# Static paddings and tables, split gate and up products, and half the loads of sums issued by ScalarE

**Profiler page.** The page is one execution under the profiler, slowest core; times in us unless marked ns, Lnnn a source line. Parts: engine busy times, 40 slices in busy tenths (PEclk is TensorE's granted clock), DMA queues, the critical chain, the costliest instruction groups (busy, mean ns, idle before and its releaser), DMA issues.

```text
span 2285.5 us, 75638 instructions
## 1 busy us (share of the span) xinstructions
PE 2059.3 (90%) x20273; PEld 1413.5 (62%) x20274; DVE 1484.3 (65%) x4326; ACT 1433.2 (63%) x3495; POOL 1453.4 (64%) x2196
## 2 busy tenths in 40 slices
PE   3789999999999999999999999999986999989997
PEld 3455666666566666666666666666554876776786
DVE  3567777787777777777777777777752443333343
ACT  2566777777677777777777777777752444444453
POOL 4346777667666777676767776767654554555565
PEclk8899999999999999999999999999996999999999
DMA  4666666666666666666666666666625787767675
GB/s 132 178 207 196 180 191 191 185 180 189 184 183 189 182 192 189 184 187 189 189 185 186 189 186 190 179 194 193 175 74 186 232 244 216 225 191 206 204 236 168
DMA packets 606363, 431.77 MB, mean 189 GB/s; under 512 B 438163, under 2 KB 550938, under 8 KB 605728
## 3 DMA queue, kind: packets, MB, share of 16 engines
q1 hardware_dynamic: 567456, 338.51, 54.0%
q0 software_dynamic: 33024, 86.57, 10.4%
q10 hardware_dynamic: 5760, 5.29, 0.7%
HBM read 234.59 MB, written 197.72 MB: 189 GB/s over the span
## 4 chain that ended last, share of the span: by engine, by line
PE 45%; issue 17%; DVE 14%; SPq 14%; DMA 3%; ACT 3%; POOL 3%; DVEq 1%; another core or an unknown queue 1%; POOLq 0%; ACTq 0%
PE mx_ps L496 10%; PE o_ps L529 7%; DVE mx L946 6%; PE o_ps L540 5%; PE ms_ps L557 4%; SPq L470 4%; SPq L460 4%; SPq L334 4%; PE ms_ps L578 3%; PE ms_ps L586 3%; PE st_ps L489 2%; PE ms_ps L558 2%; PE ms_ps L559 2%; PE mx_ps L746 2%; DVE base_t L1000 2%
## 5 line engine op out<-in xcount | busy, mean ns | idle before, releaser
L946 DVE TENSOR_REDUCE mx<-mx_ps 128x4 f32<-128x512 f32 x1024 | 685.8, 684 | 327.1 <-PE mx_ps L496 325.0
L803 ACT ACTIVATE prob<-st_ps 128x512 f32<-128x512 f32 x1024 | 604.8, 597 | 396.1 <-PE st_ps L489 389.1
L496 PE MATMUL mx_ps<-stacks 48*128 48x128 bf16 x4096 | 400.2, 222 | 77.9 <-DVE mx L946 39.2
L489 PE MATMUL st_ps<-stacks 50*128 50x128 bf16 x4096 | 399.1, 222 | 0.0
L496 PEld LDWEIGHTS mx_ps<-stacks 48*128 48x128 bf16 x4096 | 233.7, 96 | 239.8 <-issue 121.5
L529 PE MATMUL o_ps<-prob,v_sb 128*32 128x256 f32 x4096 | 334.0, 398 | 1.1 <-ACT oT L794 0.7
L746 PE MATMUL mx_ps<-w_gu_sb,prob 128*128 x1152 | 305.3, 388 | 1.8 <-ACT prob L878 0.9
L1273 POOL DMA_INDIRECT rows_dram<-rowt,posi x256 | 253.0, 988 | 72.2 <-issue 63.1
L1149 DVE TENSOR_TENSOR prob<-prob,mx_ps 128x128 f32<-128x128 f32 x288 | 82.7, 287 | 313.1 <-ACT prob L883 226.9
L489 PEld LDWEIGHTS st_ps<-stacks 50*128 50x128 bf16 x4096 | 232.9, 95 | 2.4 <-issue 1.5
L1338 POOL DMA_INDIRECT sums_dram<-stacks x144 | 141.7, 984 | 128.8 <-issue 82.9
(11 more groups left out here) (182 smaller groups left out, 4543.3 us busy)
## 6 DMA issues: line engine op xcount, KB each, us to landing
stacks<-stack_dram SPq DMA_DIRECT2D x512, 192.0 KB
stacks<-rows_dram SPq DMA_DIRECT2D x288, 130.0 KB
stack_dram<-kp SPq DMA_DIRECT2D x128, 256.0 KB
stack_dram<-qp SPq DMA_DIRECT2D x64, 384.0 KB
stacks<-base_dram SPq DMA_DIRECT2D x144, 128.0 KB
stacks<-sums_dram SPq DMA_DIRECT2D x144, 128.0 KB
x_in<-in_x SPq DMA_DIRECT2D x64, 256.0 KB
c_in<-in_ctxT SPq DMA_DIRECT2D x64, 256.0 KB
```

The source lines that it names most:

```text
L489: return pe.matmul(st_ps[k % 2][:, i * P:(i + 1) * P], k_st[p][64 * h:64 * h + KROWS, u, j, :], q_st[p][64 * h:64 * h + KROWS, u, j, :], s ...
L496: return pe.matmul(mx_ps[k % 2][:, i * P:(i + 1) * P], q_st[p][64 * h:64 * h + ROWS, u, j, :], k_st[p][64 * h:64 * h + ROWS, u, j, :], sta ...
L803: nc.scalar.activation(prob[k % 4][:, :], st_ps[k % 2][:, :], ACT.Exp, scale=float(HALF) ** -0.5).then_inc(a_exp, 1)
L946: v.tensor_reduce(mx[:, u, c * CHUNK:(c + 1) * CHUNK], mx_ps[k % 2][:, :].rearrange("p (c n) -> p c n", c=CHUNK), AX.X, ALU.max).then_inc( ...
```

**Timings so far.**

| what | before |
|---|---|
| median time of 3 runs | 2287.13 us |
| the profiled execution | 2287.17 us |
| its span | 2285.5 us |
| TensorE (PE) busy | 2059.3 us, 90% |
| VectorE (DVE) busy | 1484.3 us, 65% |
| ScalarE (ACT) busy | 1433.2 us, 63% |
| GpSimd (POOL) busy | 1453.4 us, 64% |
| moved by DMA | 431.77 MB, mean 189 GB/s |
| chain that ended last | PE 45%, issue 17%, DVE 14%, SPq 14% |

**Reference program.**

```python
x = x + xattn(ctx, layernorm(x))          # att = softmax(q1 k1) - lam * softmax(q2 k2)
h = layernorm(x)
shared = silu(h @ ws_gate) * (h @ ws_up) @ ws_down
scores = sigmoid(h @ gate_w.T); w, i = top_k(scores, 2); w = 2.5 * w / (w.sum() + 1e-20)
g = einsum('th,ehm->etm', h, w_gate); u = einsum('th,ehm->etm', h, w_up)
eo = einsum('etm,emh->eth', silu(g) * u, w_down)
x = x + einsum('te,eth->th', route(w, i), eo) + shared
```

**Patch.**

- The first row of each expert's space is fixed, and all paddings (8 transfers) are written by ScalarE's queue in the first four steps, not from a table after the last step. The tables of tiles are made on VectorE along the free axis, with two transposes at the end.
- The gate and up weights of the experts are kept as a high and a low part (`e_hi`, `e_lo`), and a tile's rows too (`rows_T`, `rows_lo`); a product is three products in the rounded fp32 type. The weights are loaded at the end of the first stage (they share memory with the operands of that stage) and split there by ScalarE and VectorE.
- From the second tile on every second load of running sums is issued by ScalarE, except for the first 12 tiles of the second choice.

```diff
-                    for h in range(DK):
-                        mm = pe.matmul(gu_ps[t.off % 2][:, 0:2 * HID], rows_T[t.off % 4][:, h * P:(h + 1) * P],
-                                       w_gu_sb[:, bass.ds(up, 1), h, :].rearrange("p e n -> p (e n)"), start=(h == 0),
-                                       stop=(h == DK - 1))
+                    for h in range(DK):
+                        mm = product(gu_ps[t.off % 2][:, 0:2 * HID],
+                                     [rows[t.off % 4][:, h * P:(h + 1) * P] for rows in (rows_T, rows_lo)],
+                                     [w[:, bass.ds(up, 1), h, :].rearrange("p e n -> p (e n)") for w in (e_hi, e_lo)],
+                                     h == 0, h == DK - 1)
...
+                if it.k is None and -3 <= it.off < 1:
+                    dram, w = ((rows_dram[0], RW), (base_dram, D), (rows_dram[1], RW), (sums_dram, D))[it.off + 3]
+                    act.wait_ge(g_set, SETUP)
+                    for i in range(2):
+                        act.dma_start(pads(dram, (0, REG - P)[i % 2]),
+                                      no_row[:, 0:w].unsqueeze(1).to_broadcast([P, E // 2, w])).then_inc(d_pad, 16)
...
+            def expert_high(first, n):
+
+                act.wait_ge(d_we[first * 2 // E], 16)
+                for e in range(first, first + n):
+                    nc.scalar.activation(rnd(e_hi[:, e]), e_in[e * 2 // E][:, e % (E // 2)], ACT.Copy).then_inc(a_wh, 1)
...
+                t = j.plus(5)
+                if t.is_in(0, N_ALL) and by_scalar(t):
...
+                    wait_par(act, d_eo, 16, t.plus(-RING))
+                    r = load(act, row_tab[0:1, bass.ds(t.idx(), 1)], N_FIRST - P)
+                    act.dma_start(part[t.off % RING][:, :],
+                                  (base_dram, sums_dram)[t.off // NT][bass.ds(r, P), :]).then_inc(d_part[t.off % RING], 16)
...
-                    nc.scalar.activation(rows_T[t.off % 4][:, :], tp_ps[t.off % 2][:, 0:D], ACT.Copy).then_inc(a_tp, 1)
+                    nc.scalar.activation(rnd(rows_T[t.off % 4][:, :]), tp_ps[t.off % 2][:, 0:D], ACT.Copy).then_inc(a_tp, 1)
...
-            def tile_and_pad(j):
-
-                tile(j)
-                if j.k is not None and j.off < MID[0] and j.off % 3 == 2:
-                    dram, row = ((rows_dram[1], no_row[:, :]), (sums_dram, no_row[:, 0:D]))[j.off % 6 // 3]
-                    e = Step(j.k, E + (j.off - 32) // 6, TURN // 6)
-                    r = load(act, pad_tab[0:1, bass.ds(e.idx(), 1)], N_FIRST - P)
-                    act.dma_start(dram[bass.ds(r, P), :], row).then_inc(d_pad[1], 16)
...
+            def expert_low(first, n):
...
+                for e in range(first, first + n):
+                    dve.wait_ge(a_wh, N_SPLIT + e + 1)
+                    v.tensor_tensor(rnd(e_lo[:, e]), e_in[e * 2 // E][:, e % (E // 2)], e_hi[:, e], ALU.subtract).then_inc(v_wl, 1)
...
             def tile(j):
+                t = j.plus(4)
+                if t.is_in(0, N_ALL):
+                    wait(dve, a_tp, 1, t, 1)
+                    wait(dve, p_gu, 1, t, -3)
+                    v.tensor_tensor(rnd(rows_lo[t.off % 4][:, :]), tp_ps[t.off % 2][:, 0:D], rows_T[t.off % 4][:, :],
+                                    ALU.subtract).then_inc(v_tp, 1)
```

More of the change, by code:

```diff
@@ L84, in program @@
     ROOM = D + RW
+    SPLIT = 12
     NOWHERE = 1 << 22
@@ L116, in program, with early @@
         ws_dn_sb = sb("ws_dn_sb", [P, D])
-        w_in = sb("w_in", [P, 3, DK, D])
+        in_lo = e_lo[:, :, :, :].rearrange("p e k n -> p (e k n)")
+        def early(n, words):
+            return in_lo[:, n * DK * D:n * DK * D + words]
+        w_hi, w_lo = (early(3 * i, 3 * DK * D).rearrange("p (n k d) -> p n k d", n=3, k=DK) for i in range(2))
+        c_hi, c_lo = ([early(6 + i + n, DK * SW).rearrange("p (k t) -> p k t", k=DK) for i in range(2)] for n in (0, 2))
+        x_hi, x_lo = (early(10 + i, DK * SW).rearrange("p (k t) -> p k t", k=DK) for i in range(2))
         gw_sb = sb("gw_sb", [P, DK, E])
@@ L125, in stack @@
             return stacks.bitcast(BF16)[:, n * SHH * SW:(n + 1) * SHH * SW].rearrange("p (u j t) -> p u j t", u=2, j=SHH)
-        q_st, k_st = [stack(0), stack(1)], [stack(2), stack(3)]
+        q_st, k_st = [stack(0), stack(2)], [stack(1), stack(3)]
         prob = [sb(f"prob{i}", [P, 512]) for i in range(4)]
-        qp = sb("qp", [P, PARTS, 512], BF16)
-        kp = sb("kp", [P, PARTS, 512], BF16)
-        q_rest = sb("q_rest", [P, 512])
+        w_in = stacks[:, 0:3 * DK * D].rearrange("p (n k d) -> p n k d", n=3, k=DK)
+        e_in = [stacks[:, i * 2 * SHH * SW // 2:(i * 2 + 2) * SHH * SW // 2].rearrange("p (e k n) -> p e k n", e=E // 2, k=DK)
+                for i in range(2)]
+        ahead = w_dn_sb[:, :, :].rearrange("p e d -> p (e d)")
+        x_in, xn = (ahead[:, i * 512:(i + 1) * 512].rearrange("p (u d) -> p u d", u=2) for i in range(2))
+        c_in = ahead[:, 1024:1536].rearrange("p (k t) -> p k t", k=DK)
+        q_rest, k_all = (ahead[:, 1536 + i * 512:2048 + i * 512] for i in range(2))
+        qp, kp = (ahead.bitcast(BF16)[:, 2 * 2560 + i * PARTS * 512:2 * 2560 + (i + 1) * PARTS * 512].rearrange(
+            "p (r n) -> p r n", r=PARTS) for i in range(2))
         nb1 = sb("nb1", [P, 2])
@@ L184, in program @@
         no_row = sb("no_row", [P, RW])
-        base = sb("base", [P, 2, E2])
-        pb = sb("pb", [P, 2, E2])
+        base = sb("base", [P, 2, TOPK, E + 1])
         hotp = sb("hotp", [P, 2, TOPK, E])
         posi = [sb(f"posi{i}", [P, 2, TOPK], U32) for i in range(2)]
[L190 to L207, removed]
@@ L208, in program @@
-        tile_row = sb("tile_row", [1, NT])
-        past = sb("past", [E2, NT])
+        first_q = sb("first_q", [P, TOPK, E])
+        tiles_i = sb("tiles_i", [P, TOPK, E], I32)
+        tiles_s = sb("tiles_s", [P, TOPK, E], I32)
+        ends = [sb(f"ends{i}", [P, TOPK, E // 2 + E]) for i in range(2)]
+        starts = sb("starts", [P, TOPK, E])
+        tile_no = sb("tile_no", [P, 2])
+        tile_q = sb("tile_q", [P, 2])
+        past = sb("past", [P, 2, TOPK, E + 1])
+        vals = sb("vals", [P, TOPK, 3, E + 1])
@@ L210, in program @@
+        of_tile = sb("of_tile", [P, 2, TOPK * 3, E + 1])
+        found = sb("found", [P, 2, TOPK, 3])
+        tile_r = sb("tile_r", [P, 2, TOPK])
         expert_tab = sb("expert_tab", [1, TOPK * NT], I32)
[L211 to L214, removed]
         row_tab = sb("row_tab", [1, TOPK * NT], I32)
-        pad_e = sb("pad_e", [1, E2])
-        pad_f = sb("pad_f", [1, E2])
@@ L218, in program @@
-        pad_tab = sb("pad_tab", [1, E2], I32)
-        rows_T = [prob[i // 2][:, i % 2 * DK * P:(i % 2 + 1) * DK * P] for i in range(4)]
+        rows_T = [sb(f"rows_T{i}", [P, DK * P]) for i in range(4)]
+        rows_lo = [sb(f"rows_lo{i}", [P, DK * P]) for i in range(4)]
         gate = [prob[2][:, i * HID:(i + 1) * HID] for i in range(4)]
@@ L232, in program @@
         d_base = [sem(f"d_base{i}") for i in range(2)]
-        d_padb = sem("d_padb")
-        d_pad = [sem(f"d_pad{k}") for k in range(TOPK)]
+        d_late, d_pad = sem("d_late"), sem("d_pad")
         d_row = [sem(f"d_row{i}") for i in range(RING)]
@@ L237, in program @@
         d_eo = [sem(f"d_eo{i}") for i in range(RING)]
-        v_tab, p_tab, v_row, v_pad = sem("v_tab"), sem("p_tab"), sem("v_row"), sem("v_pad")
+        v_tab, p_tab, v_row = sem("v_tab"), sem("p_tab"), sem("v_row")
+        v_tp, d_dn = sem("v_tp"), sem("d_dn")
+        d_we = [sem(f"d_we{i}") for i in range(2)]
         p_tp, a_tp, p_gu, a_gate, v_hid = sem("p_tp"), sem("a_tp"), sem("p_gu"), sem("a_gate"), sem("v_hid")
         p_hp, a_hT, p_eo, v_res = sem("p_hp"), sem("a_hT"), sem("p_eo"), sem("v_res")
-        g_ones, g_tok = sem("g_ones"), sem("g_tok")
+        g_ones, g_tok, g_tab = sem("g_ones"), sem("g_tok"), sem("g_tab")
         p_xT, p_v, p_q, p_k = sem("p_xT"), sem("p_v"), sem("p_q"), sem("p_k")
@@ L315, in program @@
         LAST = MID[1] + (N_ALL - 10 - MID[1]) // TURN * TURN
-        assert (MID[0] - 32) // TURN * (TURN // 6) == E and (MID[0] - 32) % TURN == 0
+        assert (MID[0] - 32) % TURN == 0
         def tiles(eng, body):
@@ L331, in tiles, with by_scalar @@
                 body(Step(None, j))
+        def by_scalar(t):
+            return t.off % 2 == 1 and not (t.k is None and NT <= t.off < NT + SPLIT)
         def load(eng, entry, most):
@@ L335, in load, with pads @@
                                   skip_runtime_bounds_check_because="VectorE clamps the tables' entries")
[L337 to L341, removed]
+        def pads(rows, g0):
+            return rows.rearrange("(g r) w -> r g w", r=REG)[g0:g0 + P]
         def rnd(ap):
@@ L384, in put_max, with load_experts, load_down @@
                                  mxT[u][2 * SHH * h:2 * SHH * (h + 1), :]).then_inc(d_m[u], 16)
+            def load_experts(i):
+                sp.wait_ge(p_st, NCH * (NS - 1 + i))
```

(142 more changed lines are left out.)

109 lines of the change are left out of this document (29 added, 80 removed).

**Forecast.** The prediction took DMA to bind the expert tiles after the change, at 1.53 us a tile. Its sum: 2287 - 70 (tiles) - 10 (between the stages) + 8 (paddings at the start) = 2215 us, between 2160 and 2262.

**After the run.** Run time went up by 8.9%.

The kernel became slower: 2491.92 us (median of 10 runs, 2481.69 to 2502.44) against 2291.2 us for the kernel before in as many runs. The ratio is 1.0885, with a 95% interval of 1.0858 to 1.0911. The span of the profiled execution grew by 200.0 us, from 2285.5 to 2485.5 us.

The account below looks back on a forecast made before the run.

Parts of the forecast that it names:

- The attention steps stay as they are: Attention steps, ahead of the expert tiles: no change in time, so no term in the sum.
- the tiles give back some 70 us: Second stage, 288 expert tiles: about 513 us, or 1.78 us each, falling to 1.53 us a tile, some 70 us gained.
- SyncE's pace of 1.83 us a tile falling to 1.37 us: Expert tiles: SyncE loses a quarter of its issues, so its queue needs 1.37 us a tile instead of 1.83.
- TensorE's work falling from 1.6 to 1.3 us a tile: Expert tiles: single-pass products replace the slow ones, cutting TensorE's estimated work per tile from 1.6 to 1.3 us.
- DMA binding at a share of 0.87: Expert tiles: 1.33 us of transfers a tile, at a DMA share of about 0.87, set the pace at 1.53 us.
- The stretch between the stages: Between attention and tiles: padding writes and long tables go, weight loads and splits come in; 10 us gained.
- The paddings at the start: Start of the kernel: 8 MB of paddings move there, where DMA already has a share of 0.66; 8 us lost.
- The way named for a slower end: DMA engines already at their limit, and weight loads and splits between the stages costing some 25 us: about 2310 us; chance 0.05.

**Why the prediction was wrong.**

The forecast was 2215 us, between 2160 and 2262, faster; the kernel took 2491.92 us.

**"The attention steps stay as they are" is the step that failed.** One small edit moved the logits of the router ahead of the shared expert's first product in chunk 3 of each attention step. The logits need a PSUM bank that ScalarE empties only then. Before, the product, 1.1 us of work that waits for nothing, ran in that time; after, TensorE idled through it, 95.2 us in 61 waits against 36.6 us in 58. After such a wait of 1.76 us the granted clock was at its half level (1.2 GHz) for about 10 us, and the same product took 2.05 instead of 1.11 us; the clock fell after 56 of the 61 waits, and over the attention stage it averaged 0.89 instead of 0.98. This is the main cause of the measured outcome: with nothing but this order put back the changed kernel took 2303.8 us instead of 2491.9 us, and this order alone in the kernel before made it 2464.9 us. The stretch from the first to the last exponential of the attention took 1811 us in the changed kernel and 1622 us with the order put back, 188 us less. With the wait filled by a superfluous copy of that product, which is about as long as the wait, it took 1660 us at full clock: 150 of the 188 us go with the fall of the clock, and 38 us with the time of the wait itself. The Trainium skill, page "TensorE: Matmul & The Clock Gate", section "HAM oscillation — how this bites in real kernels", tells of a kernel that waits in each pass of a loop, for some 3 to 5 us, and has its clock drop each time. This trace agrees in kind, with 0.89 over the stage; but here shorter waits were enough, of 1.1 to 2.0 us. The prediction gave no reason for leaving the attention out and read no row of the wait that ended at the logits, though the trace of the kernel before shows it (36.6 us in 58 waits for ScalarE's copy).

**That the tiles give back some 70 us failed too.** From the first to the last tile they took 530.5 instead of 518.1 us. So even with the logits' order put back the kernel, at 2303.8 us, was slower than before. Three terms stood in the sum for the tiles:

- SyncE's pace of 1.83 us a tile falling to 1.37 us: SyncE did leave the chain that ended last. Half of the tiles' chain was its queue before, and after it was 88% TensorE's; but the tiles got no quicker. With the logits put back the tiles took 534.9 us; with all loads of sums by SyncE besides they took 551.6 us, and SyncE was on the chain again. By these traces, from two chips, the share taken over by ScalarE is worth some 17 us, and by the times some 7 us, not clear of noise. The Trainium skill, page "Trainium Kernel Development and Optimization", section "Key Constraints", says that issuing transfers from several engines saves no more than the issuing sequencer's time; the trace agrees in so far as the DMA share among the tiles did not rise (0.74 before, 0.69 after).
- TensorE's work falling from 1.6 to 1.3 us a tile: mis-sized. Undisturbed tiles (the fifth percentile of the period) fell from 1.63 to 1.48 us only. By these figures 288 undisturbed tiles would take 469 us before and 426 us after, 43 us less; but the time beyond that grew from 49 to 104 us. And three products made the stage longer, not shorter: with one plain product in their place the tiles took 519.8 instead of 534.9 us and the kernel 2291.5 instead of 2303.8 us. The undisturbed tile is shorter, but more tiles are late: TensorE idles 17.0 us ahead of rows' transposes without anything in the trace that ends it, against 2.3 us. What makes them late stays open.
- DMA binding at a share of 0.87: never reached; over all tiles it was 0.69.

**The stretch between the stages** was forecast to gain 10 us: from the last exponential to the first tile's rows 46.8 us became 41.5 us. The sign was right and the term half as large; no run tells the paddings and tables that went from the weight loads and splits that came in.

**The paddings at the start** were forecast to cost 8 us: the first exponential came 14.8 us later, with a single wait of TensorE for its operands of 16.8 us (7.9 us before). With the logits put back, 12.5 us of that come back in the steps after it (1622.4 against 1634.9 us from the first to the last exponential); the first steps no longer load the experts' weights, which may be why, but no run tells it apart.

**The way named for a slower end**, transfers at their limit and weight loads exposed between the stages, was not the one: DMA had a share of 0.69 among the tiles, and that stretch became shorter.

**What to carry to other kernels.**

Where an engine waits for a buffer in each pass of a loop, ask what work stands ahead of that wait: an edit that only swaps two independent pieces of work can uncover it. On TensorE an uncovered wait can cost more than its length, since the granted clock may fall after it: here 58.6 us of added waits, most of them of 1 to 2 us, went with a loss of 176 us. Even superfluous work in their place was cheaper (2339 against 2492 us). Shortening an engine's undisturbed time per tile (1.63 to 1.48 us) promises little when late tiles lift the mean (1.80 us before and 1.85 us after); look at the late tiles first.

**What the hardware did that was not expected.**

A wait of 1.40 us left the clock at 1.00, and one of 1.76 us at the same place in the next step was followed by about 10 us at half of it. The length alone does not tell them apart: a wait of 1.08 us in another step was followed by a fall, and one of 1.45 us by none. In the kernel before, waits of up to 0.9 us at that place stand in 58 of the 64 steps; the clock fell after 13 of them and averages 0.98. The cost through the clock (150 us) was over twice that of the added waits (58.6 us).
